# Macaron transformer on eight cores: refinement of the vector lengths through PSUM, no shifted residual copy, own blocks on ScalarE, and the mask in 32-column matmuls

**Trace summary.** One profiled execution on the slowest core, in us unless ns is written; L12 is line 12 of the kernel. 1 busy time (PEld: TensorE's weight loads), 2 busy tenths in 40 slices (PEclk: granted clock), 3 DMA queues, 4 the chain that ended last, 5 costly groups with the idle time before them and its releaser, 6 DMA issues.

```text
span 1253.8 us, 29618 instructions; the slowest of 8 cores (1225.4 to 1253.8 us)
## 1 busy us (share of the span) xinstructions
PE 1018.0 (81%) x11042; PEld 752.5 (60%) x11042; DVE 975.5 (78%) x2122; ACT 842.4 (67%) x1912; POOL 497.4 (40%) x463
## 2 busy tenths in 40 slices
PE   2788888888878888888667788888888798898895
PEld 1566666666656666666443556666666576676674
DVE  2888998898898989898724687876988867877773
ACT  2577686786876876877732477677678757757654
POOL 5444444445444435444300343443444433344330
PEclk9898998999998999999878789878999969879676
DMA  7210210220220020021100220210211201100000
GB/s 218 66 28 2 61 44 2 57 47 2 53 45 7 11 75 20 2 60 45 67 1 1 55 48 2 60 44 1 60 45 28 72 6 49 44 13 6 10 6 7
DMA packets 65469, 46.04 MB, mean 37 GB/s; under 512 B 52016, under 2 KB 53808, under 8 KB 65072
## 3 DMA queue, kind: packets, MB, share of 16 engines
q1 hardware_dynamic: 65328, 44.15, 13.7%
HBM read 37.67 MB, written 0.18 MB: 30 GB/s over the span
## 4 chain that ended last, share of the span: by engine, by line
PE 32%; DVE 31%; ACT 20%; issue 14%; DMA 1%; DVEq 1%; SPq 0%; POOL 0%; POOLq 0%; ACTq 0%
DVE q_terms L1045 5%; PE psum L492 5%; PE psum L391 5%; DVE newton L950 4%; DVE k_terms L1045 3%; ACT khat L797 3%; PE psum L453 3%; DVE newton L947 3%; PE psum L456 3%; ACT band L775 3%; PE psum L607 3%; ACT band L783 3%; PE psum L577 3%; PE psum L454 2%; DVE k_normed L1058 2%
## 5 line engine op out<-in xcount | busy, mean ns | idle before, releaser
L1311 POOL TENSOR_TENSOR probs<-probs,inv_sum 128x512 f32<-128x512 f32 (+1 forms) x96 | 89.8, 935 | 266.2 <-DVE inv_sum L1015 266.2
L509 PE MATMUL psum<-khat,q_rotated 128*32 128x256 f32 x2608 | 176.7, 404 | 0.0
L797 ACT ACTIVATE khat<-k_normed 32x512 f32<-32x512 f32 (+2 forms) x192 | 107.9, 562 | 97.1 <-DVE k_normed L1058 94.8
L1318 POOL TENSOR_TENSOR k_rotated<-k_terms 128x512 f32<-128x512 f32 (+2 forms) x96 | 107.1, 1116 | 163.0 <-DVE k_terms L1045 162.4
L1324 POOL TENSOR_TENSOR q_rotated<-q_terms 128x512 f32<-128x512 f32 (+2 forms) x96 | 107.5, 1120 | 145.9 <-DVE q_terms L1045 145.9
L391 PE MATMUL psum<-inv_rows,row_sel 128*128 128x64 f32 (+1 forms) x768 | 105.9, 282 | 69.7 <-DVE inv_rows L953 69.3
L391 PEld LDWEIGHTS psum<-inv_rows,row_sel 128*128 128x128 f32 x768 | 95.8, 194 | 105.1 <-DVE inv_rows L953 103.1
L492 PE MATMUL psum<-band,V 128*64 128x128 f32 (+2 forms) x1344 | 127.7, 331 | 25.7 <-ACT band L783 19.9
L1305 POOL TENSOR_TENSOR probs<-probs,inv_q 128x512 f32<-128x512 f32 (+1 forms) x96 | 94.5, 984 | 135.4 <-DVE probs L1036 135.4
L453 PE MATMUL psum<-xs,wqk_split 128*128 128x256 f32 (+2 forms) x384 | 128.6, 335 | 15.0 <-ACT xs L741 12.5
L1045 DVE SCALAR_TENSOR_TENSOR k_terms<-psum,vecs,rotary 128x512 f32<-128x512 f32 (+2 forms) x192 | 118.3, 658 | 26.3 <-ACT squares L803 26.3
(11 more groups left out here) (128 smaller groups left out, 2211.5 us busy)
## 6 DMA issues: line engine op xcount, KB each, us to landing
wqk<-w_qk_dram SPq DMA_DIRECT2D x48, 256.0 KB, 6.0
wv<-w_v_dram SPq DMA_DIRECT2D x12, 512.0 KB, 6.2
wo<-w_o_dram SPq DMA_DIRECT2D x12, 512.0 KB, 3.9
khat<-khat SPq DMA_DIRECT2D x48, 128.0 KB, 2.5
rotary<-rot_dram SPq DMA_DIRECT2D x2, 2048.0 KB, 12.0
w<-w_dram SPq DMA_DIRECT2D x12, 341.0 KB, 4.5
w<-w_dram SPq DMA_DIRECT2D x12, 192.0 KB, 3.2
V<-mask_dram SPq DMA_DIRECT2D x1, 768.0 KB, 6.1
```

Of the source, the lines that this page charges most:

```text
L509: last = mm(bank[WIN * q:WIN * (q + 1), j * width:(j + 1) * width], qr[:, ab, WIN * w:WIN * (w + 1)], khat[:, gv, ab, :, WIN * w:WIN * (w ...
L797: last = run(khat[rows, gw, :, h, WIN:WIN + TOK[m]], k_normed[rows, :, 0:TOK[m]], ACT.Copy)
L1318: tt(k_rotated[:, :, 0:t], k_terms[:, 0::2, 0:t], k_terms[:, 1::2, 0:t], ALU.add).then_inc(k_rot, 1)
```

**Old kernel.**

| | us |
|---|---|
| median of 3 runs (lowest, highest) | 1268.0 (1255.54, 1273.07) |
| the profiled execution, its time | 1255.58 |
| its span on the slowest core (core 7) | 1253.8 |
| TensorE matmul busy | 1018.0 (81%) |
| VectorE busy | 975.5 (78%) |
| ScalarE busy | 842.4 (67%) |
| GpSimd busy | 497.4 (40%) |

**Reference program.**

```python
def attn_layer(x, Wqkv, qs, ksc, Wo):          # x: shift_tokens(x)
    q, k, v = split(x @ Wqkv)                  # per head
    q = l2norm(q) * qs;  k = l2norm(k) * ksc
    q = q*cos*scale + rotate_half(q)*sin*scale
    k = k*cos/scale + rotate_half(k)*sin/scale
    return local_attention(q, k, v) @ Wo       # softmax over 2 windows, masked, scale 8
def ffn_layer(x, g, bln, W1, b1, W2, b2):      # x: shift_tokens(x)
    xn = (x - mean) / sqrt(var + 1e-5) * g + bln
    a, gate = split(xn @ W1 + b1)
    return a * gelu(gate) @ W2 + b2
for i in range(6):
    x = attn_layer(shift_tokens(x), ...) + x
    x = ffn_layer(shift_tokens(x), ...) + x
# shift_tokens: features 64..127 come from the token before (zero for the first)
x = x + 0.5 * stack(layernorm(x)); x = x + attention(layernorm(x)); x = x + 0.5 * stack(layernorm(x))
```

**Change tried.** In the refinement of the lengths, ScalarE squares the guess (scaled by half of ROOT_UP squared), and VectorE does two operations in place of three, with the clamped product read from the PSUM bank of the sums and written to PSUM. The copy `z_shift` of the residual is gone: the mean is two accumulating matmuls whose weights are zero for one half of the features, and centring is two instructions on the two halves. The column that some cores must zero is now zeroed in the state itself, once. The first own block of each slot is placed by ScalarE with the others, not by VectorE. The mask enters the score bank by four matmuls of 32 columns, not by one of 128.

```diff
+        guess_sq = sb("guess_sq", [P, 2, CTL * WIN])
-        newton = sb("newton", [P, 2, 2, CTL * WIN])
-        z_shift = sb("z_shift", [P, CT])
+        p_newton = psum[:, 3, 2 * CTL * WIN:4 * CTL * WIN].rearrange("p (a s) -> p a s", a=2)
...
# TensorE, scores
-                        mm(bank[:, 0:TL[m] * width], identity16[:], mask16[:, MASK_OF[m], 0:TL[m] * width],
-                           start=True, stop=False, skip_group_check=True)
+                        for q in range(WPT):
+                            mm(bank[WIN * q:WIN * (q + 1), 0:TL[m] * width], identity16[:, WIN * q:WIN * (q + 1)],
+                               mask16[:, MASK_OF[m], 0:TL[m] * width], start=True, stop=False, skip_group_check=True)
...
# TensorE, lengths
-                        need(pe, clamped, u)
+                        need(pe, newtoned, u)
...
# TensorE, mean
-                        pe.wait_ge(z_shifted, n)
-                        mm(p_mean[:, 0:TOK[n - 1]], mean_w[:], z_shift[:, 0:TOK[n - 1]], start=True, stop=True)\
+                        m = n - 1
+                        pe.wait_ge(z_mid_set, n)
+                        mm(p_mean[:, 0:TOK[m]], mean_half_w[:, 0, :], mid_of(m), start=True, stop=False)
+                        mm(p_mean[:, 0:TOK[m]], mean_half_w[:, 1, :], shifted_by_one(Z_mid, m, slice(0, P)), start=False, stop=True)\
                             .then_inc(mean_done, 1)
...
# ScalarE, shift_in (low_input on VectorE alike: one instruction for the high half in every step)
-                before, col = shifted_by_one(Z, n, HIGH), CORE_COL[n]
...
+                run(xs[HIGH, 0, 0:TOK[n]], shifted_by_one(Z, n, HIGH), ACT.Copy).then_inc(xs_ready, 1)
...
# ScalarE, place
-                        for q in range(own_from, min(WPT, WINS[m])):
+                        for q in range(min(WPT, WINS[m])):
...
# ScalarE, guess_lengths
+                        need(act, rooted, u)
                         run(guess[:, :, 0:used], log_norm2[:, :, 0:used], ACT.Exp, scale=-0.5).then_inc(guessed, 1)
+                        act.wait_ge(guessed, u + 1)
+                        run(guess_sq[:, :, 0:used], guess[:, :, 0:used], ACT.Square, scale=0.5 ** 0.5 * ROOT_UP)\
+                            .then_inc(guess_squared, 1)
...
# VectorE, root_lengths
-                        dve.wait_ge(guessed, u + 1)
+                        dve.wait_ge(guess_squared, u + 1)
                         need(dve, spread_k, u)
                         need(dve, q_turned, u)
-                        newton_root(inv_rows[:, :, 0:used], guess[:, :, 0:used], norm2[:, :, 0:used],
-                                    (newton[:, 0, :, 0:used], newton[:, 1, :, 0:used]), newtoned, u + 1, ALU.max, NORM_EPS ** 2)\
+                        v.scalar_tensor_tensor(out=p_newton[:, :, 0:used], in0=pL.rearrange("p (a s) -> p a s", a=2)[:, :, 0:used],
+                                               scalar=NORM_EPS ** 2, in1=guess_sq[:, :, 0:used], op0=ALU.max, op1=ALU.mult)\
+                            .then_inc(newtoned, 1)
+                        dve.wait_ge(newtoned, u + 1)
+                        v.scalar_tensor_tensor(out=inv_rows[:, :, 0:used], in0=p_newton[:, :, 0:used], scalar=1.5,
+                                               in1=guess[:, :, 0:used], op0=ALU.subtract, op1=ALU.mult, reverse0=True)\
                             .then_inc(rooted, 1)
...
# VectorE, removed with its three calls' waits (placed_too)
-                    def place_own(w):
...
-                            last = v.tensor_copy(band[rows, 0:nj, :, WIN * q:WIN * (q + 1)], probs_t[rows, 0:nj, :, 1, :])
-                        last.then_inc(placed_too, 1)
...
# VectorE, residual and centre
-                        v.tensor_copy(z_shift[LOW, 0:t], mid_of(m)[LOW, :])
...
-                            v.tensor_copy(z_shift[HIGH, 0:t], before).then_inc(z_shifted, 1)
...
-                        v.tensor_tensor(centred[:, 0:t], z_shift[:, 0:t], p_mean[:, 0:t], ALU.subtract).then_inc(centred_set, 1)
+                        v.tensor_tensor(centred[LOW, 0:t], mid_of(m)[LOW, :], p_mean[LOW, 0:t], ALU.subtract)
+                        v.tensor_tensor(centred[HIGH, 0:t], shifted_by_one(Z_mid, m, HIGH), p_mean[HIGH, 0:t], ALU.subtract)\
+                            .then_inc(centred_set, 1)
```

More of the change, by code:

```diff
@@ L53 @@
 FIRST_MASK, NEXT_MASK = range(2)
-PLACED_TOO = 1
 KEYS_TOO = 2
@@ L173, in macaron @@
         mean_w = sb("mean_w", [P, P])
+        mean_half_w = sb("mean_half_w", [P, 2, P])
         row_sel = sb("row_sel", [P, WPT, P])
@@ L252, in macaron @@
             sem(s) for s in ("summed", "clamped", "logged", "guessed", "rooted", "q_turned"))
-        newtoned, ln_newtoned = sem("newtoned"), sem("ln_newtoned")
+        guess_squared, newtoned, ln_newtoned = sem("guess_squared"), sem("newtoned"), sem("ln_newtoned")
         spread_k, k_norm, keys_set, keys_set_too = sem("spread_k"), sem("k_norm"), sem("keys_set"), sem("keys_set_too")
@@ L256, in macaron @@
         rows_summed, sums_inverted, normed = sem("rows_summed"), sem("sums_inverted"), sem("normed")
-        transposed, placed, placed_too = sem("transposed"), sem("placed"), sem("placed_too")
+        transposed, placed = sem("transposed"), sem("placed")
         valued, o_saved, v_proj, v_saved = sem("valued"), sem("o_saved"), sem("v_proj"), sem("v_saved")
-        o_proj, z_mid_set, z_shifted = sem("o_proj"), sem("z_mid_set"), sem("z_shifted")
+        o_proj, z_mid_set = sem("o_proj"), sem("z_mid_set")
         mean_done, centred_set, ln_squared, var_done = sem("mean_done"), sem("centred_set"), sem("ln_squared"), sem("var_done")
@@ L264, in macaron @@
         gates_up, values_up, gelu_done, hidden_set = sem("gates_up"), sem("values_up"), sem("gelu_done"), sem("hidden_set")
-        ff_down, z_done = sem("ff_down"), sem("z_done")
+        ff_down, mid_whole, z_whole, z_done = sem("ff_down"), sem("mid_whole"), sem("z_whole"), sem("z_done")
         n_mean, n_centred, n_squared, n_var, n_logged, n_guessed, n_rstd, n_spread, n_done = (
@@ L275, in macaron @@
         block = ctx.enter_context(nc.Block())
-        STATES, CONSTS, CASTS, CONSTS_SET, CLEARED = 2 * 16, 7 * 16, 2, 4, 3
+        STATES, CONSTS, CASTS, CONSTS_SET, CLEARED = 2 * 16, 7 * 16, 2, 8, 3
         def has(g, back, prev, cur):
@@ L549, in heads @@
                         pe.wait_ge(placed, v + 1)
-                        pe.wait_ge(placed_too, v + 1)
                         m, gv = divmod(v, GROUPS)
@@ L766, in save_v, with place @@
                             .then_inc(v_saved, 1)
-                    def place(v, own_from=0):
+                    def place(v):
                         m = v // GROUPS
@@ L864, in body @@
                         if prev:
-                            place(u - 2, own_from=PLACED_TOO)
+                            place(u - 2)
                         if cur:
@@ L940, in _ @@
             v.memset(mean_w[:], 1.0 / D).then_inc(consts_set, 1)
+            for half, (rows, others) in enumerate(((LOW, HIGH), (HIGH, LOW))):
+                v.memset(mean_half_w[rows, half, :], 1.0 / D).then_inc(consts_set, 1)
+                v.memset(mean_half_w[others, half, :], 0.0).then_inc(consts_set, 1)
             v.memset(eps[:], LN_EPS * ROOT_UP ** 2).then_inc(consts_set, 1)
@@ L943, in _ @@
             dve.wait_ge(consts_set, CONSTS_SET)
[L945 to L953, removed]
             def newton_rstd(tl, count):
                 used = tl * WIN
-                return newton_root(ln_rows[:, 0:used], ln_guess[:, 0:used], p_var[:, 0:used],
-                                   (ln_newton[:, 0, 0:used], ln_newton[:, 1, 0:used]), ln_newtoned, count, ALU.add, LN_EPS)
+                first, work = ln_guess[:, 0:used], ln_newton[:, :, 0:used]
+                v.scalar_tensor_tensor(out=work[:, 0, :], in0=first, scalar=-0.5 * ROOT_UP ** 2, in1=first,
+                                       op0=ALU.mult, op1=ALU.mult).then_inc(ln_newtoned, 1)
+                dve.wait_ge(ln_newtoned, 2 * count - 1)
+                v.scalar_tensor_tensor(out=work[:, 1, :], in0=p_var[:, 0:used], scalar=LN_EPS, in1=work[:, 0, :],
+                                       op0=ALU.add, op1=ALU.mult).then_inc(ln_newtoned, 1)
+                dve.wait_ge(ln_newtoned, 2 * count)
+                return v.scalar_tensor_tensor(out=ln_rows[:, 0:used], in0=work[:, 1, :], scalar=1.5, in1=first,
+                                              op0=ALU.add, op1=ALU.mult)
             def layer_norm(k):
@@ L965, in layer_norm @@
                 dve.wait_ge(n_spread, k + 1)
-                v.tensor_tensor(Z[:, 1:1 + S], N_centred, psum[:, 1, :], ALU.mult).then_inc(n_done, 1)
+                if k == 2:
+                    v.tensor_tensor(Z[:, 1:FREE], N_centred[:, 0:FREE - 1], psum[:, 1, 0:FREE - 1], ALU.mult)
+                    v.scalar_tensor_tensor(out=Z[:, FREE:FREE + 1], in0=N_centred[:, FREE - 1:FREE], scalar=role[:, 0:1],
```

(43 more changed lines are left out.)

**Outcome.** The edit saved 6.9% of the run time.

The changed kernel takes 1179.6 us (median of 4 runs, 1178.9 to 1181.7) against 1268.7 us before: a ratio of 0.9315, 95% interval 0.9256 to 0.9374, so 89 us less. The forecast was 1221 us, 47 us less. The profiled execution took 1181.7 us, with spans of 1168.0 to 1179.9 us and a granted TensorE clock of 0.914 on the slowest core (0.897 before, at 1253.8 us). Some executions of each kernel have one die slower at a lower granted clock; the ratios leave these out.

The account below looks back on a forecast made before the run. The prediction held that no single engine bounds the kernel, as TensorE, VectorE and ScalarE hand work to each other. Terms -62 +25 +20 -20 -10 = -47 took 1268 to 1221 us, range 1185 to 1257 us.

Parts of the forecast that it names:

- five parts: Newton steps -62, square on ScalarE +25, own block +20 and -20, residual copy with mean and centring -10: sum -47 us.
- the largest term: Newton steps in root_lengths: 88 us of chain shrink to some 26 us, if every second step is on it: -62 us.
- The failed step: Residual copy in front of the mean goes; centring becomes two instructions and the mean two matmuls: net -10 us.
- No single engine bounds this kernel: In each of 96 head-group slots of about 13 us, TensorE, VectorE and ScalarE hand work to each other.
- forecast -62 and +25: Root_lengths: -62 us from shorter Newton steps; +25 us for ScalarE's square, if most of its 96 are on the path.
- The reason given: First two Newton steps (620, 656 ns) run while GpSimd rotates keys or queries; their length was read as SBUF contention.
- forecast +20 and -20 us: First own block: +20 us for ScalarE placing it before the awaited band, -20 us for VectorE reaching the next product earlier.
- The two effects: Own block costs ScalarE 36 us before the band; VectorE, relieved of 48.9 us busy, reaches the next product earlier.
- The forecast's strongest adverse case: ScalarE gains about 65 us, TensorE waits for band: about 1260 us (within 2%: 0.22) or 1285 us (slower: 0.06).
- The mask: forecast nothing: Four 32-column mask matmuls may run beside each other; they were given no gain.

**Why the prediction was wrong in its amount.**

The forecast of 1221 us summed five parts to -47 us; the kernel took 1179.6 us, 89 us less than before. The direction was right, and so was the mechanism of the largest term, the length refinement. Starting from the kernel with the refinement, the own block and the residual copy all as before (1268.8 us: the zeroed column and the new mask, which stayed, gained nothing), the parts were measured one after another: residual copy gone 1228.7 us; own block to ScalarE 1215.9; refinement through PSUM 1179.6. In this order they make -40, -13 and -36 us.

**The main cause of the outcome.** Two parts: the shifted residual copy gone from VectorE's order of work (-40 us) and the length refinement through PSUM (-36 us). Both make VectorE deliver earlier what ScalarE and TensorE wait for. The shares depend on the order, as the two parts strengthen each other. With the own block left on VectorE, the refinement alone gave 1236.2 us (some -30 us), the removed copy alone 1228.7 us (-40 us), and both together 1165.6 us (-103 us, not -70). The forecast added its terms as if they were independent.

**The failed step: the residual copy, forecast at -10 us, measured at -40 us** in that order, -66 us out of the final kernel, and -71 us where the refinement is new and the own block on VectorE (1236.2 to 1165.6 us). The forecast set the copy's busy time against what replaced it (a second centring instruction and a second mean matmul), and placed the copy "in front of the mean". It also stands in front of the clamp of the lengths, which ScalarE waits for before it can make the guess and then place the band. The trace of the kernel before shows it (start, us):

```profile
445.23 1.28 POOL L1318 TENSOR_TENSOR k_rotated<-k_terms 128x512 f32<-128x512 f32 x1 [0.24 <-DVE k_terms L1045]
...
445.51 1.14 DVE L1130 COPY z_shift<-Z_mid 64x256 f32<-64x256 f32 x1
446.67 0.29 DVE L1138 COPY z_shift<-Z_mid 64x256 f32<-64x256 f32 x1
446.99 0.29 DVE L1099 TENSOR_SCALAR norm<-psum 128x128 f32<-128x128 f32 x1
...
447.32 0.31 ACT L814 ACTIVATE log_norm<-norm 128x128 f32<-128x128 f32 x1 [3.44 <-DVE norm L1099]
```

ScalarE stood idle 3.44 us, and from 445.51 to 446.96 us of that VectorE made the two copies, then the clamp. With the copy, in whichever of the kernels, ScalarE's total wait for the clamp was 87 to 93 us on every core; without it, 57 to 69 us (up to 74 us on two cores of the run with the old mask). With all else as before the difference is some 29 us, most of the copies' own time (34 us busy in the kernel before, 24 times 1.4 us): the delay is passed on nearly in full. In the final kernel the same copy put back cost 66 us, and two copies of the same shapes that nothing reads cost 61 us on the slowest core and about 44 us on the others. So the order of VectorE's work is what counts; the mean's dependence on the copy can make a third at most. VectorE need not be full for it: in the final kernel it was busy 81% of the first stack and 70% of the second, and the copy cost more there than where VectorE was busy 90%.

**Why the loss can exceed the copy's own time: TensorE's clock.** With the copy back in the final kernel, TensorE stood idle for 2.7 us before the values, waiting for the band:

```profile
803.24 1.98 PE L493 MATMUL psum<-band,V 128*64 128x160 f32 x16 [2.71 <-ACT band L777]
```

and the clock went from full speed to half, 2.4 to 1.2 GHz, at the end of that gap and stayed there for about 10 us, with TensorE busy nearly throughout (busy us of TensorE, its weight loads, VectorE, ScalarE and GpSimd; then the granted clock):

```profile
798.00:802.00 4.00, 2.37 (x20) 2.10 (x19) 3.62 (x10) 3.92 (x9) 1.04 (x1) 1.00 0.01 2
802.00:806.00 4.00, 2.76 (x20) 2.42 (x21) 1.46 (x4) 3.54 (x9) 0.47 (x1) 0.60 0.84 220
806.00:812.00 6.00, 6.00 (x68) 4.26 (x70) 2.78 (x8) 3.71 (x10) 2.58 (x4) 0.50 0.07 23
812.00:818.00 6.00, 6.00 (x85) 4.47 (x80) 4.29 (x10) 4.87 (x14) 1.88 (x3) 0.91 0.26 55
```

Over the span the granted clock was 0.865 with the copy and 0.914 without. At two levels a mean of 0.865 is 27% of 1243.6 us at half speed, 336 us, against 17% of 1179.9 us, 203 us. TensorE's busy time rose from 977.1 to 1023.6 us with 24 mean products fewer to make, and its idle time from 202.8 to 220.0 us. So 46 of the 64 us between these two spans are matmuls that took longer, and only 17 us are waiting. All cores agree: idle 202 to 206 us without the copy, 219 to 222 us with it. Where the old refinement still held VectorE back, the copy added about the same idle time (225 to 230 us without it, 241 to 246 us with it), but only about 15 us of busy time in the mean of the cores, against 50 us here. That is where 40 us there and 66 us here part. The kernel with the two unread copies shows the clock almost by itself: in one execution, core 1 and the seven others had the same idle time (218 us against 220 to 222 us), but core 1, at a clock of 0.877, not 0.895 to 0.898, was busy 1019 us, not 996 to 999 us, and took 1237 us, not 1218 to 1220 us. The Trainium skill, page "TensorE: Matmul & The Clock Gate", section "Part 1: The HAM clock gate (the "warmup" mystery)", describes the gate as having those two rates and as dropping to the lower one on idleness, and the windows above agree. The final kernel has such drops too: it waited 1.80 us for the band at 810.70 us, and its clock read 0.55 and 0.60 in the stretches 814 to 816 and 816 to 818 us. That the clock is the amplifier is read from these rows; no run held the clock fixed while it changed the copy.

**"No single engine bounds this kernel": too even a reading.** It rested on the shares of the chain (TensorE 32%, VectorE 31%) and the busy shares of the whole span. In the first stack VectorE was busy 90%, TensorE 85% and ScalarE 76%. That would have made VectorE's work the first suspect, but not given the amount: the refinement took 96 us of busy time off VectorE for 36 us, the own block 49 us for 13 us, and the residual copy 34 us for 40 us. What counted was what stood behind each instruction.

**The length refinement: forecast -62 and +25, together -37 us; measured -36 us** from the final kernel, -30 us alone on the kernel before, but -63 us with the residual copy gone and the own block on VectorE (1228.7 to 1165.6 us). That the forecast met the first two is in part luck of the setting. The estimates of 0.28 us for the step through PSUM and 0.3 us for the square were 0.27 and 0.30 us. The reason given, contention with GpSimd for SBUF, held: the two steps with their operands back in SBUF took 626 and 637 ns, and the kernel 1210.5 us, though one operation of three stayed off VectorE. So 31 of the 36 us come from the PSUM operands. GpSimd's rotations, which the forecast named, are not the only ones to meet: its splitting of the weights lies beside the first step at 411.06 us. The Trainium skill, page "SBUF — State Buffer", section "Who interferes with whom", says that a VectorE instruction with two SBUF inputs contends with a GpSimd instruction that reads SBUF, while one with at most one SBUF input and outside the two-port modes does not. The traces agree on both sides: beside a GpSimd operation, the VectorE step with two SBUF inputs took 1.24 us, and the one with an input in PSUM 0.27 us.

**The own block: forecast +20 and -20 us, so nothing; measured -13 us with the old refinement (residual copy gone), +14 us in the final kernel.** The two effects were named, and their balance depends on the rest of the kernel. With VectorE free of the long steps, ScalarE is at 87% and its band copies lead the chain at 7% and 5%; the own block handed back to VectorE gave 1165.6 us, 14 us better than the change as a whole. The forecast's strongest adverse case, TensorE waiting for the band instead of for inv_rows, is real, but smaller than the gain. Its waits (us in total, times, longest) before:

```profile
PE psum L391 <- DVE inv_rows L953: 69.3, 60, 2.7
PE psum L486 <- ACT band L783: 31.1, 28, 5.6
PE psum L492 <- ACT band L783: 19.9, 20, 1.9
```

and after:

```profile
PE psum L486 <- ACT band L777: 47.4, 28, 7.2
PE psum L492 <- ACT band L777: 39.6, 27, 2.9
...
PE psum L391 <- DVE inv_rows L1094: 13.0, 15, 1.2
```

The waits for the band rose from 51 to 87 us, those for inv_rows fell from 69 to 13 us.

**The mask: forecast nothing, measured nothing gained** (1175.5 us with one matmul of 128 columns, 1179.6 us with four of 32; a ratio of 0.932 in both cases).

**What to carry to other kernels.**

Take the bound from stretches of one stage, not from the whole span; then ask of each instruction what is queued behind it on its engine, be that engine full or not, since a copy in a fixed order delays all that follows and not just its reader. Where a VectorE operation with SBUF operands runs two to four times longer than its twin of the same shape, look for the GpSimd operation beside it, and try one operand in PSUM before taking operations away. Once one part of a change is in, measure the other parts again: here the own block's move had turned from a gain into a loss, and two parts that gave 30 and 40 us alone gave 103 us together.

**What the runs showed of the hardware that was not expected.**

- A 64x256 copy from SBUF to SBUF on VectorE, which takes about 0.29 us alone, took 1.14 us each time it stood beside GpSimd's rotation of the keys: 1.14 us in all ten such copies between 60 and 560 us. Copies meet the same contention as the Newton steps.
- Removing one of two contended VectorE steps does not remove its time: with two steps in SBUF the last one moved under the GpSimd operation and went from 275 to 637 ns in the mean.
- Two copies per step that no instruction reads, 27 us busy in all, cost 44 us on seven cores and 61 us on the slowest, with the granted clock down from 0.92 to 0.90 and 0.877. TensorE's idle time rose by the same 16 us or so on all eight; the rest is busy time at the lower clock.
